# Stage boundaries, the last chunk and the first loads of a six-stage attention program

### What does this kernel compute?

```python
def conv_ref(x, ...):                       # layer 0, on the group-normed input
    attn1 = softmax(einsum('bhnd,bhmd->bhnm', Q1, K1) * scale)
    attn2 = softmax(einsum('bhnd,bhmd->bhnm', Q2, K2) * scale)
    lam = exp(sum(lambda_q1 * lambda_k1)) - exp(sum(lambda_q2 * lambda_k2)) + LAMBDA_INIT
    out = einsum('bhnm,bhmd->bhnd', attn1 - lam * attn2, V)
    out = out / sqrt(mean(out * out) + EPS) * rms_scale * (1.0 - LAMBDA_INIT)
    return einsum('oc,bcn->bon', out_w, out.transpose(0, 1, 3, 2).reshape(B, 2 * C, N))

def attn_ref(x, ...):                       # layer 1, on the layer-normed tokens
    attn = softmax(where(causal, q @ k.T * scale, -inf))
    par = layer_norm(x + (attn @ v) @ o_w + o_b)
    seq = linear_recurrence(par, ...)       # cumulative sums of K V and K, and a division
    seq = layer_norm(par + seq)
    gate = sigmoid(concatenate([par, seq]) @ cg_w + cg_b)
    merged = gate * par + (1.0 - gate) * seq
    return layer_norm(merged + gelu(merged @ ffn_w1 + ffn_b1) @ ffn_w2 + ffn_b2)

x = x + conv_ref(group_norm(x))
t = tokens(x)
t = t + attn_ref(layer_norm(t))
t = t + routed_ffn_ref(layer_norm(t))       # only the upper half of the tokens by score
```

### What was edited?

1. The block that cleared a stage's semaphores is gone. GpSimd clears them within the next stage, at its start or after its first own work, so that the semaphores of two stages are held at once. Only the last stage keeps a clearing block.
2. In the last chunk of differential attention, VectorE's list of tiles to add up grows from 4 of the 18 (3, 7, 11 and 15) to 7 (3, 7, 11, 13, 14, 16 and 17), and GpSimd keeps the other 11. TensorE makes the sums already spread over 64 rows each, and VectorE inverts them straight from PSUM; the four transfers through HBM are left out for this chunk.
3. The first keys of differential attention are loaded by ScalarE's queue, the first queries by SyncE's, and TensorE waits for the two halves (j = 0, 1) of queries and keys apart, instead of for all twelve loads. The rows of ones are set by GpSimd, and TensorE waits for them only ahead of the first scores.
4. In causal attention, a pad of zeros and a row of ones become one fill with ones (its partner in the queries is zero there). The six fills are shared by VectorE and GpSimd, and the last two aren't waited for at the start. The first keys are loaded by ScalarE's queue.
5. In the recurrence, the first weights are loaded by ScalarE's queue, and GpSimd instead of VectorE fills two value buffers.

```diff
--- before.py
+++ after.py
@@ -55,27 +55,18 @@
     used = []
 
     def sem(name):
-        used.append(ctx.enter_context(nc.semaphore(f"{tag}_{name}")))
+        used.append(signals.enter_context(nc.semaphore(f"{tag}_{name}")))
         return used[-1]
-
-    def clear():
-
-        with nc.Block() as block:
-            @block.gpsimd
-            def _(pool):
-                for s in used:
-                    pool.sem_clear(s)
-    ctx.callback(clear)
-    return sb, ps, sem
-
-
-def norm_and_project(nc, x, wqk, wv, gmat, qk_hi, qk_lo, v_rows):
+    return sb, ps, sem, used
+
+
+def norm_and_project(nc, signals, stale, x, wqk, wv, gmat, qk_hi, qk_lo, v_rows):
...
@@ -252,7 +244,7 @@
     MAX_BANKS = 3
     PBUF = 9
     NEGS = 4
-    QK_LOADS = 2 * 2 * PARTS
+    QK_LOADS = 2 * PARTS
     FULL = 512
     PARTS_OF_KEYS = -(-N // FULL)
     SUMS_AT, ROWS_AT, COMPACT_AT, NORMAL_AT = 1, 4, 2, 4
@@ -262,8 +254,12 @@
     on_dve = [g for g in range(STEPS) if g % 4 == 3]
     on_pool = [g for g in range(STEPS) if g not in on_dve]
     ND, NPOOL = len(on_dve) - 1, len(on_pool) - 1
-    add_after = {1: 1, 3: 2, 5: 3}
+    add_after = {1: (1,), 3: (2,), 5: (3,)}
+    end_dve = on_dve[:-1] + [13, 14, 16, 17]
+    end_pool = [g for g in range(STEPS) if g not in end_dve]
+    end_after = {1: (1,), 3: (2,), 4: (3, 4), 5: (5, 6)}
     TOTAL = CHUNKS * BATCHES
+    END = CHUNKS - 1
 
     def span(q):
 
...
@@ -382,8 +378,9 @@
                     sp.wait_ge(s_norm, q + 1)
                     sp.dma_start(o_rows[:, q // PER_HEAD + 1, queries(q)], normed[:, 0:span(q)[1]]).then_inc(s_st_o, 16)
 
+                load(0, range(1))
                 sp.dma_start(ident_sb[:], ident).then_inc(s_const, 16)
-                load(0, range(5))
+                load(0, range(2, 5))
                 for i, l in enumerate(lambdas):
                     sp.dma_start(lam_in[:, i, :], l.rearrange("h d -> (h d)").partition_broadcast(P)).then_inc(s_lamin, 16)
                 for q in range(CHUNKS):
@@ -395,14 +392,11 @@
 
                         sp.wait_ge(s_pv, q * BATCHES + 1)
                         load(n + 1, PIECES[c])
-                invert_sums(CHUNKS - 1)
                 store(CHUNKS - 1)
                 sp.wait_ge(s_st_o, CHUNKS * 16)
 
             @block.tensor
             def _(pe):
-                pe.wait_ge(s_ones, 8)
-                pe.wait_ge(s_ident, 1)
 
...
@@ -422,8 +416,8 @@
                 def max_of(u):
                     q, j, s, h = max_work[u]
                     n = q // PER_HEAD
-                    if u == 0 or max_work[u - 1][0] // PER_HEAD < n:
-                        pe.wait_ge(s_ld[n % 2], (n // 2 + 1) * QK_LOADS * 16)
+                    if u == 0 or max_work[u - 1][0] // PER_HEAD < n or (q % PER_HEAD == 0 and max_work[u - 1][1] < j):
+                        pe.wait_ge(s_ld[n % 2][j], (n // 2 + 1) * QK_LOADS * 16)
                     if u >= MAX_BANKS:
                         pe.wait_ge(s_red, u - MAX_BANKS + 1)
                     at, keys = span(q)[0] + s * P, keys_of(h)
@@ -457,6 +451,18 @@
                                            tile_position=(0, VD * j))
                     mm.then_inc(s_pv, 1)
 
+                def end_sums():
+
+                    w = span(END)[1]
+                    bank = free(slot["sum", END])
+                    pe.wait_ge(s_accp, END * NPOOL + len(end_pool) - 1)
+                    pe.wait_ge(s_accd, END * ND + len(end_dve) - 1)
+                    for part in (sum_pool, sum_dve):
+                        for j in range(2):
+                            mm = pe.matmul(bank[VD * j:VD * (j + 1), 0:w], ones[:], part[:, j, 0:w],
+                                           start=part is sum_pool, stop=part is sum_dve, tile_position=(0, VD * j))
+                    mm.then_inc(s_ring, 1)
+
                 def sums(q):
                     w = span(q)[1] // 2
                     bank = free(slot["sum", q])
@@ -484,6 +490,8 @@
 
                 for u in range(FIRST_MAXES):
                     max_of(u)
+                pe.wait_ge(s_ones, 8)
+                pe.wait_ge(s_ident, 1)
                 rows(0)
                 scores_and_maxes(-1, range(FIRST_MAXES, LEAD))
                 for e in range(TOTAL):
@@ -494,7 +502,7 @@
                     pv_batch(e)
                     if b == SUMS_AT and q > 0:
                         sums(q - 1)
-                sums(CHUNKS - 1)
+                end_sums()
 
             @block.scalar
             def _(act):
@@ -535,6 +543,9 @@
                     w = span(q)[1] // 2
                     act.activation(sums_sb[:, 0:w], ring[at % BANKS][:, 0:w], ACT.Copy).then_inc(s_taken, 1)
 
+                for r, src in enumerate((qk_hi, qk_lo, qk_hi)):
+                    first_keys = src.rearrange("b (h j d) n -> (b h) j d n", j=2, d=HD)[H0, 0, :, :]
+                    act.dma_start(ks[0][0][r * HD:(r + 1) * HD, :].bitcast(F32), first_keys).then_inc(s_ld[0][0], 16)
                 act.wait_ge(s_lam, 2)
                 act.activation(lam_exp[:], lam_sum[:], ACT.Exp).then_inc(s_lamexp, 1)
                 place_rows(0)
@@ -549,21 +560,14 @@
                         take_sums(q - 1)
                     if b == BATCHES - 1 and q >= 0:
                         take_out(q)
-                take_sums(CHUNKS - 1)
 
             @block.vector
             def _(dve):
-                for par in range(2):
-                    for j in range(2):
-                        dve.memset(ks[par][j][ROWS:ROWS + 1, :].bitcast(F32), 1.0).then_inc(s_ones, 1)
                 dve.memset(ones[:], 1.0).then_inc(s_ones, 1)
                 dve.memset(neg_lam[:], 0.0).then_inc(s_ones, 1)
 
                 dve.memset(out_ps[:], 0.0).then_inc(s_ones, 1)
                 dve.memset(out_sb[:], 0.0).then_inc(s_ones, 1)
-
-                dve.wait_ge(s_const, 16)
-                dve.tensor_copy(ident_r[:], ident_sb[:]).then_inc(s_ident, 1)
 
                 def lambdas_ready():
...
@@ -605,15 +609,16 @@
                                       negate=True).then_inc(s_neg, 1)
 
                 def add_up(q, i):
-                    g, w = on_dve[i], span(q)[1]
+                    mine = end_dve if q == END else on_dve
+                    g, w, last = mine[i], span(q)[1], len(mine) - 1
                     dve.wait_ge(s_taken, slot["score", q * STEPS + g, 1] + 1)
                     if q * ND + i > 1:
                         dve.wait_ge(s_accd, q * ND + i - 1)
-                    if i == ND and q > 0:
+                    if i == last and q > 0:
 
                         dve.wait_ge(s_ring, slot["sum", q - 1] + 1)
                     acc = probs[on_dve[0] % PBUF] if i == 1 else run_dve
-                    to = sum_dve if i == ND else run_dve
+                    to = sum_dve if i == last else run_dve
                     dve.tensor_tensor(to[:, :, 0:w], acc[:, :, 0:w], probs[g % PBUF][:, :, 0:w], ALU.add
                                       ).then_inc(s_accd, 1)
 
@@ -624,9 +629,18 @@
                         dve.wait_ge(s_factors, q * 16)
                     dve.reciprocal(compact_inv[:, 0:n], compact[:, 0:n]).then_inc(s_inv, 1)
 
+                def end_invert():
+                    at, w = slot["sum", END], span(END)[1]
+                    dve.wait_ge(s_ring, at + 1)
+                    dve.wait_ge(s_norm, END)
+                    dve.reciprocal(recip[:, 0:w], ring[at % BANKS][:, 0:w]).then_inc(s_inv, 1)
+
                 def normalise(q):
                     w = span(q)[1]
-                    dve.wait_ge(s_recip, (q + 1) * 32)
+                    if q == END:
+                        dve.wait_ge(s_inv, END + 1)
+                    else:
+                        dve.wait_ge(s_recip, (q + 1) * 32)
                     dve.wait_ge(s_oev, q + 1)
                     if q > 0:
                         dve.wait_ge(s_st_o, q * 16)
@@ -634,6 +648,8 @@
 
                 for u in range(FIRST_MAXES):
                     max_of(u)
+                dve.wait_ge(s_const, 16)
+                dve.tensor_copy(ident_r[:], ident_sb[:]).then_inc(s_ident, 1)
...
                     if b == COMPACT_AT and (q + 1) % PER_HEAD == 0 and q + 1 < CHUNKS:
                         scale_values(q // PER_HEAD + 1)
                     if b == NORMAL_AT and q > 0:
                         normalise(q - 1)
-                invert(CHUNKS - 1)
-                normalise(CHUNKS - 1)
+                end_invert()
+                normalise(END)
 
             @block.gpsimd
             def _(pool):
+                for par in range(2):
+                    for j in range(2):
+                        pool.memset(ks[par][j][ROWS:ROWS + 1, :].bitcast(F32), 1.0).then_inc(s_ones, 1)
...
+                for s in stale:
+                    pool.sem_clear(s)
                 for q in range(CHUNKS):
                     w = span(q)[1]
-                    for i, g in enumerate(on_pool):
+                    mine = end_pool if q == END else on_pool
```

(118 more changed lines are left out.)

22 lines of the change are left out of this document (13 added, 9 removed).

### What did one profiled run look like?

The page is one execution under the profiler, slowest core; times in us unless marked ns, Lnnn a source line. Parts: engine busy times, 40 slices in busy tenths (PEclk is TensorE's granted clock), DMA queues, the critical chain, the costliest instruction groups (busy, mean ns, idle before and its releaser), DMA issues. The chain is left out here.

```text
span 5339.6 us, 68289 instructions
## 1 busy us (share of the span) xinstructions
PE 4968.2 (93%) x23988; PEld 3051.7 (57%) x23988; DVE 3456.5 (65%) x5195; ACT 2365.5 (44%) x5309; POOL 2878.0 (54%) x1506
## 2 busy tenths in 40 slices
PE   8799999999999999999999699699996988988699
PEld 4466666666666666666666344477764555555355
DVE  3478788888878888878878355555544444454484
ACT  3255555555555555555555322144442333333332
POOL 0089889889899889988888511166670000000000
PEclk9899999999999999999999788799997999999999
DMA  6611111111111111111110355512201000000101
GB/s 224 212 41 43 26 39 47 44 30 40 40 46 41 34 32 46 47 30 37 40 47 13 80 162 162 148 44 55 68 16 63 24 24 13 17 18 12 55 4 54
DMA packets 230078, 295.91 MB, mean 55 GB/s; under 512 B 83518, under 2 KB 213254, under 8 KB 222222
## 3 DMA queue, kind: packets, MB, share of 16 engines
q1 hardware_dynamic: 229776, 292.06, 19.7%
HBM read 178.11 MB, written 113.87 MB: 55 GB/s over the span
## 5 line engine op out<-in xcount | busy, mean ns | idle before, releaser
L671 POOL TENSOR_TENSOR diff_run_pool<-diff_run_pool,diff_probs 128x768 f32<-128x768 f32 x1056 | 2099.6, 1988 | 233.7 <-ACT diff_probs L514 107.2
L594 DVE TENSOR_REDUCE diff_maxes<-diff_max 128x1 f32<-128x512 f32 (+1 forms) x2880 | 1620.4, 628 | 456.0 <-PE diff_max L430 455.8
L514 ACT ACTIVATE diff_probs<-diff_ring 128x384 f32<-128x384 f32 x3456 | 1389.4, 508 | 846.8 <-PE diff_ring L419 805.0
L455 PE MATMUL diff_out_ps<-diff_probs,diff_vs 128*64 128x384 f32 x6912 | 1241.6, 494 | 0.0
L430 PE MATMUL diff_max<-diff_ks,diff_qs 96*128 96x512 f32 (+1 forms) x2880 | 1164.5, 406 | 42.1 <-DMA diff_ks<-qk_hi 29.4
L419 PE MATMUL diff_ring<-diff_qs,diff_ks 97*128 97x384 f32 x3456 | 986.5, 340 | 1.3 <-ACT diff_qs L521 0.4
L430 PEld LDWEIGHTS diff_max<-diff_ks,diff_qs 96*128 96x128 f32 x2880 | 546.5, 190 | 435.2 <-issue 341.7
L455 PEld LDWEIGHTS diff_out_ps<-diff_probs,diff_vs 128*64 128x64 f32 x6912 | 444.8, 136 | 505.6 <-issue 290.3
L419 PEld LDWEIGHTS diff_ring<-diff_qs,diff_ks 97*128 97x128 f32 x3456 | 654.0, 189 | 98.0 <-ACT diff_probs L514 6.1
L2048 POOL MEMSET ffn_before<- 128x128 f32 x1 | 0.2, 204 | 987.9 <-POOLq L63 987.9
L1312 DVE TENSOR_REDUCE causal_maxes<-causal_max 128x2 f32<-128x768 f32 (+2 forms) x252 | 219.9, 873 | 250.7 <-PE causal_max L1187 167.4
(11 more groups left out here) (230 smaller groups left out, 5933.1 us busy)
## 6 DMA issues: line engine op xcount, KB each, us to landing
qk_hi<-proj_hi SPq DMA_DIRECT2D x12, 1536.0 KB, 5.8
qk_lo<-proj_lo SPq DMA_DIRECT2D x12, 1536.0 KB, 9.6
diff_qs<-qk_hi SPq DMA_DIRECT2D x64, 288.0 KB, 4.3
diff_ks<-qk_hi SPq DMA_DIRECT2D x64, 288.0 KB, 6.1
diff_recip<-row_factors SPq DMA_DIRECT2D x192, 96.0 KB, 2.8
o_rows<-diff_normed SPq DMA_DIRECT2D x96, 192.0 KB, 1.9
v_rows<-proj_vst SPq DMA_DIRECT2D x12, 768.0 KB, 7.6
diff_qs<-qk_lo SPq DMA_DIRECT2D x32, 288.0 KB, 5.3
```

The source lines that it names most:

```text
L455: mm = pe.matmul(out_ps[VD * j:VD * (j + 1), 0:w], vs[n % 2][:, g, j, :], probs[g % PBUF][:, j, 0:w], start=g == 0, stop=g == STEPS - 1, t ...
L514: act.activation(probs[g % PBUF][:, j, 0:w], ring[at % BANKS][:, 0:w], ACT.Exp, scale=SCALE).then_inc(s_taken, 1)
L594: dve.tensor_reduce(maxes[q % 2][:, j, s:s + 1, h], max_ps[u % MAX_BANKS][:, 0:w], AX.X, ALU.max).then_inc(s_red, 1)
L671: pool.tensor_tensor(to[:, :, 0:w], acc[:, :, 0:w], probs[g % PBUF][:, :, 0:w], ALU.add).then_inc(s_accp, 1)
```

### How fast was the old version?

| | us |
|---|---|
| device time, median of 3 runs (5335.23 to 5339.29) | 5336.15 |
| device time of the profiled execution | 5341.33 |
| span of the profiled execution | 5339.6 |
| TensorE busy (93% of the span) | 4968.2 |
| VectorE busy (65%) | 3456.5 |
| GpSimd busy (54%) | 2878.0 |
| ScalarE busy (44%) | 2365.5 |
| first DMA issue of differential attention, at | 228.03 |
| first DMA issue of the head norm stage, at | 3019.10 |
| first DMA issue of causal attention, at | 3389.55 |
| first DMA issue of the recurrence, at | 4014.07 |
| first DMA issue of the routed feed-forward, at | 5003.43 |
| last store issue of the head norm stage, at | 3381.50 |
| last store issue of causal attention, at | 4009.51 |
| issue of the recurrence's mean_mat, the last of its first weights, at | 4020.05 |
| GpSimd's last addition for the last chunk of differential attention ends at | 3002.97 |
| VectorE, reciprocal of 128x384, one | 2.55 |
| VectorE, addition of two 128x768 tiles in the last chunk, one | 2.57 |
| VectorE, a multiplication of 128x384 in the last chunk, with nothing else running | 0.56 |
| store of a chunk, 192 KB, from issue to landing | 1.9 |

### What was predicted before the run?

TensorE, busy for 93% of the span, was taken to bound the stages inside, with the gains at their seams. Terms 14 + 9 + 9 + 13 + 3 = 48 us; 5336 - 48 = 5288 us, range 5272 to 5304.

### What happened to the run time?

The edit saved 0.9% of the run time.

The kernel takes 5286.75 us after the change (median of 4 runs, 5282.58 to 5291.30), against 5335.69 us before it (median of 4 runs in the same comparison, 5334.13 to 5339.29). That is 48.9 us less; the ratio is 0.991, with a 95% interval of 0.9898 to 0.9922, that is 42 to 54 us.

What follows compares the result with a forecast made beforehand.

Steps and rivals of the forecast that it cites:

- the clearing blocks: Stage seams: each clearing block costs 1.4 to 3.4 us, more with more semaphores; five go, an estimated 14 us.
- The start of differential attention: First matmul waits for loads until 247.08, 19 us after first issue; half the bytes, in two queues: about 9 us.
- The end of differential attention: With shared additions, sums start near 3000 and the last store goes out near 3005, 9 us earlier.
- The start of causal attention: TensorE waits for VectorE's fills; sharing them with GpSimd gains 13 us, some of it given back to later loads.
- The recurrence's earlier weights: First matmul waits for mean_mat, last of six weights behind six loads; from ScalarE's queue some 3 us earlier.
- The way to a slower kernel: Long attention: later GpSimd alters phase, 0.7 us per 96 chunks, 67 us, about 5355 us; slower by over 0.2%: 0.02.

### Why was the prediction right?

The prediction added up five gains at the pauses of TensorE, 48 us, and expected 5288 us. The main cause is shown: the kernel lost this time in the pauses between and around its stages, and the change took 43 us of them away: in the traces 17.4 us at the five seams (from a stage's last store to the next stage's first load), 7.0 and 9.4 us at the start and end of differential attention, 6.9 us at the start of causal attention and 2.4 us at that of the recurrence. The measured time, 5286.75 us, is 48.9 us shorter (42 to 54). Each part was also run alone; the five savings, 19.5, 7.3, 12.9, 5.6 and 10.7 us, add up to 56 us, and their intervals of 5 us or more to either side allow the difference. Point by point:

- That the clearing blocks lie on the path, and cost more with more semaphores, was right. They were put at 14 us together, an estimate from the first and last block; the five seams gave 17.4 us between the traces, and the kernel before with this alone took 5317.11 us against 5336.57 us, 19.5 us less. GpSimd reached the block's barrier 1.2 us after the others for 17 semaphores and 6.1 us after them for 87. Cleared within the next stage, in time in which loads are awaited, they cost nothing that shows.
- The start of differential attention was put at 9 us, from half the bytes and two queues. It gave 7.0 us between the traces and 7.3 us alone. The halves waited for apart made it: with all loads back in one queue the first matmul came 11.1 us after the first load's issue, against 11.6 us with two queues and 18.6 us before.
- The end of differential attention was put at 9 us. It gave 9.4 us between the traces and 12.9 us alone (interval 6.4 to 16.5). It was worked out from an earlier start of the sums, the reciprocal and the product, one after the other on chip, and so it went: after the change the last store was issued 4.7 us after the sums began, against 11.2 us before, and the sums began 1.4 us after TensorE's last matmul with the values, against 4.4 us before. VectorE's two last additions took 0.94 and 0.96 us; GpSimd had finished by then.
- The start of causal attention was the term that was mis-sized: 13 us were to be gained and kept, and 6.9 were between the traces (4 us, if compared with those traces of the old start that had the shorter run-up). The first matmul did come 13.5 us earlier. But it was followed by an 8.0 us wait for the third chunk's queries, which are issued behind the second chunk's queries and the rest of the keys and values, with the DMA engines already full (a share of 1.06 over those 20 us). Alone, this part was worth 5.6 us, with an interval from 10 us to nothing that leaves out the 13. The prediction said that some of it would be given back to later loads, but put this at nothing in its sum.
- The recurrence's earlier weights were put at 3 us. The first matmul came 2.4 us earlier between the traces, and 1.1 to 1.6 us earlier in two kernels with this part or its queue alone. Alone, with its two fills, the part measured 10.7 us (4 to 15); its queue alone gave 6.9 us and its fills alone 4.9 us. What goes beyond the start lies in the trips of the stage's loop, at 153.5 us with a mean granted clock of 0.98 and 157.8 us with 0.94 to 0.95. The stretch from first matmul to last store was 960 to 961 us in the two traces with both the queue and the fills, and 966 to 969 us in the eight others. Whether the change has a part in that is open.
- The way to a slower kernel, GpSimd entering the long attention later and each of 96 chunks costing 0.7 us more, did not happen. From its first matmul to its last values the attention took 2747.0 us after the change and 2751.1 us before, and 2750.6 us with only its start changed.

Forecast and result agree within a microsecond (48 and 48.9 us less), and that is luck beyond the right mechanism. Semaphores were put 3 us too low, the start of differential attention 2 us and that of causal attention 6 us too high, so the terms as measured sum to 43 us. The other 6 us of the difference of the medians come from inside the stages, where the prediction expected nothing; the recurrence, 7.5 us shorter in the trace, could hold them, but this is not shown.

That the second queue brings so little agrees with the Trainium skill, "DMA: Bandwidth & Descriptors", section "Issuing engines are not separate DMA queues". It states that loads started by different engines run on the same 16 DMA engines, and that a second issuer only saves the time of issuing. The traces agree: with one queue the first matmuls of the two attentions came 0.6 us earlier and 1.3 us later. In the recurrence, where six loads stand ahead of the first weights at some 0.5 us an issue, the second queue saved 2.2 us.

### What carries over to other kernels?

In a program of several stages, measure each seam from the last store's issue to the first matmul behind it, and look in it for serial housekeeping of one engine, for waits on more loads than the first work needs, and for fills on the critical engine. A seam gained by starting earlier is only worth what the next wait on the same loads leaves of it: follow the loads up to the third or fourth piece of work, not only to the first matmul. When the DMA engines are full, order the loads by first use and wait for them piece by piece; another queue adds little, except where the needed load stands behind many issues. And compare medians, not two traces: here the spans differ by 58.7 us, the medians by 48.9 us.

### What did the runs show of the hardware?

- GpSimd took 0.07 us for each semaphore that it cleared (1.2 us for 17, 1.9 us for 27, 6.1 us for 87).
- Of VectorE's additions of two 128x768 tiles in the kernel before, the third of each chunk took 2.2 us on average, the second 1.2 us and the first 1.5 us, with GpSimd adding meanwhile in nearly all; after GpSimd had finished, two took 0.94 and 0.96 us. But half of the second additions took no more than 0.96 us either, so that GpSimd is at work does not by itself make one slow. What decides it was not tested. In the kernel before (one tile's view: count, ns minimum/median/maximum, first and last start):

```profile
L617 DVE TENSOR_TENSOR diff_run_dve<-diff_run_dve,diff_probs x96: 948/959/2589, 292.0 to 2988.8; 128x768 f32<-128x768 f32 x96
L617 DVE TENSOR_TENSOR diff_sum_dve<-diff_run_dve,diff_probs x96: 1872/2295/2592, 301.3 to 2994.9; 128x768 f32<-128x768 f32 x96
```

- VectorE's multiplication of 128x384 took 0.56 us with GpSimd at rest, and 1.05 us on average (up to 1.77 us) over the chunks of the kernel before in which GpSimd was adding.
- A fill of one row of 2304 elements took GpSimd 1.97 us and VectorE 1.98 us, and a fill of 33 rows 2.02 and 1.98 us.
- Trips of the recurrence with the same work took 153.5 us at a mean granted clock of 0.98 and 157.8 us at 0.94 to 0.95, in one and the same execution, and in six of the ten traces in one repeating order.
